# A transformer block with a new order of stages: weights split in the fill, first expert products between the last exponentials

### What does this kernel compute?

```python
mod = (silu(c) @ wmod).reshape(16, 6, 1, -1)
sa, ca, ga, sb, cb, gb = (mod[:, n] for n in range(6))
ga, gb = (sign(g) * maximum(abs(g), 0.25) for g in (ga, gb))
h = layernorm(x) * (1 + ca) + sa                  # x: 16 batches, 256 rows, 128 wide
x = x + ga * attention(h)                         # 16 heads of 8, rotated q and k, causal softmax
h = layernorm(x) * (1 + cb) + sb
x = x + gb * ffn(h)
# ffn: scores = softmax(h @ gate_w.T); two experts of 8 for a token, weights normalised, a capacity
#      for each expert over all tokens in order; y = sum of weight * (silu(g) * u) @ down, inner 128,
#      plus 2 shared experts without a weight
```

### What was edited?

The expert weights are loaded raw into the buffers of the exponentials (`probs`) during setup and split from there, so that batch 0's exponentials wait for the split. Stages `h1`, `h1_high` and `h1_low` of batch 0 are issued in setup. The constant ones of `k_apart` come with its clearing instead of by DMA. Heads are taken in another order, so that the four heads read by one partition lie together in `qk_rows` (4 KB instead of 1 KB). The input of batches 4 to 15 is loaded batch by batch. The gates are broadcast behind batch 1's keys in the DMA issue order. The value products of a batch are three stages instead of five. The first four experts of the first group use one pair of PSUM banks (0 and 1), and may stand ahead of the last batch's exponentials, which use banks 2 and 3. All times in the table are new, and batches and groups at both ends have shifts of their own.

```diff
-NP = 5
+NP = NU // 2
 NL = 2
 NQ = 3
+EARLY = 4
...
-        put_ones.0 -106.23, put_ones.1 3.38, put_gates 3.43, load_gates 19.33, put_ones.2 19.43""",
...
+    ("act", "once"): """
+        clear_v.2 -137.46, clear_k.0 -129.09, w_high.0 -101.42, w_high.1 -96.06, clear_v.3 -91.55,
+        get_first -89.77, clear_k.1 -75.57, load_down -71.47, clear_k.2 -60.54, w_high.2 -56.71,
+        w_high.3 -46.42, w_high.4 -27.15""",
...
+    ("sp", "once"): """
+        put_gates -100.64, load_gates -43.65""",
...
+    ("dve", "prepare"): """
+        stats 0.00, norm 11.50, h1_low 28.90, rope.0 34.53, rope.1 35.56""",
...
+    ("pe", "first"): """
+        gu.0 349.53, gu.1 354.70, gu.2 356.77, gu.3 358.33""",
...
+SHIFTS = {
+    ("sp", "move"): {0: -100.8, 1: -73.15, 2: -48.26, 3: -32.84, 12: -0.5, 13: 3.94, 14: 12.43, 15: 62.5},
+    ("dve", "prepare"): {0: -100.94, 1: -86.28, 2: -71.73, 3: -41.24, 12: 0.92, 13: -0.57, 14: 3.37, 15: 9.42},
...
+    ("pe", "weigh"): {0: -32.54, 1: -31.54, 2: -15.08, 3: -2.93, 12: 1.69, 13: 9.18, 14: 12.1, 15: 14.08},
...
+    ("pe", "first"): {0: -46.37, 1: 0.07, 6: 8.99, 7: 47.5},
...
+    ("pe", "experts"): {0: -31.52, 1: 0.03, 6: 44.55, 7: 116.81},
...
-        for entry in filter(None, plan.get(engine, "").split(",")):
-            stage, time = entry.split()
-            due += [(float(time) + period * n, stage, n) for n in range(count)]
...
+def expert_banks(s):
+    return 0 if s < EARLY else s % 2
+def banks_freed(s):
+    return max([p + 1 for p in range(max(s - 2, 0), s) if expert_banks(p) == expert_banks(s)], default=0)
...
-    qk_rows = nc.dram_tensor("qk_rows", [B, P, 4, S], F32, kind="Internal").ap()
+    qk_rows = nc.dram_tensor("qk_rows", [B, 2, 2, P, S], F32, kind="Internal").ap()
...
-        k_apart = [sb(f"k_apart{n}", [P, NA, NG, S], F32R) for n in range(NQ)]
+        k_apart = [sb(f"k_apart{n}", [P, NG, NA, S], F32R) for n in range(NQ)]
...
+        qk_weights = wqkv_sb[:, 0:2 * D].rearrange("p (j a r) -> p j r a", j=2, a=NA)
...
+        def q_slot(b, slot):
+            return q_all[b % NQ][W * slot:W * slot + W, :, :].bitcast(F32), rows_of(b, slot // 2, 0)
+        def k_slot(b, slot, g):
+            at = W * slot + DK * g
+            return k_apart[b % NQ][at:at + DK, g, :, :].bitcast(F32), rows_of(b, slot % 2, 1)[DK * g:DK * g + DK]
...
+        raw_part = lambda n: probs[n // 2][:, N * (n % 2):N * (n % 2) + N]
...
-            sp.dma_start(x_all[:, 4 * NT:, :], tiles[:, 4 * NT:, :]).then_inc(x_rest, 16)
+            for n in range(0, PARTS, 2):
+                cols = slice(n * N, min(n + 2, PARTS) * N)
+                sp.dma_start(probs[n // 2][:, 0:cols.stop - cols.start], wgu[:, cols]).then_inc(w_loaded[n // 2], 16)
+            def load_x(b):
+                if b + 4 < B:
+                    part = slice(NT * (b + 4), NT * (b + 5))
+                    sp.dma_start(x_all[:, part, :], tiles[:, part, :]).then_inc(x_rest[b % 4], 16)
...
-            def put_ones(_, n):
-                sp.wait_ge(ones_made, 1)
-                sp.wait_ge(k_clear[n], 1)
-                sp.dma_start(k_apart[n][KS:KM, :, :, :].rearrange("r a g q -> r a (g q)").bitcast(F32),
-                             max_ones.unsqueeze(1).to_broadcast([2 * NG, NA, NG * S])).then_inc(ones_put[n], 16)
...
-                    sp.dma_start(qk_rows[b, :, 2 * s:2 * s + 2, :], hilo[:, s, :, :].bitcast(F32)).then_inc(stored, 16)
-            def rows_of(b, lo, j):
-                return qk_rows[b].rearrange("(a r) (s j) q -> r a s j q", a=NA, s=2)[:, :, lo, j, :]
+                    sp.dma_start(qk_rows[b, s].rearrange("j p q -> p j q"), hilo[:, s, :, :].bitcast(F32)
+                                 ).then_inc(stored, 16)
             def get_q(b):
                 if b >= NQ:
                     sp.wait_ge(exp_scores, NR * (b - NQ + 1))
                 if b == 0:
                     return
-                for slot, lo in enumerate((0, 0, 1)):
-                    if slot % 2 == 0:
-                        sp.wait_ge(lo_stored if lo else hi_stored, 16 * (b + 1))
-                    sp.dma_start(q_all[b % NQ][W * slot:W * slot + W, :, :].bitcast(F32), rows_of(b, lo, 0)
-                                 ).then_inc(q_loaded[b % NQ], 16)
+                sp.wait_ge(hi_stored, 16 * (b + 1))
+                for slot in (0, 1):
+                    sp.dma_start(*q_slot(b, slot)).then_inc(q_loaded[b % NQ], 16)
             def get_k(b):
+                sp.wait_ge(hi_stored, 16 * (b + 1))
                 if b < NQ:
                     sp.wait_ge(k_clear[b], 1)
                 else:
                     sp.wait_ge(exp_scores, NR * (b - NQ + 1))
-                for slot, lo in enumerate((0, 1, 0) if b else (0, 1)):
-                    sp.wait_ge(lo_stored if lo else hi_stored, 16 * (b + 1))
+                for slot in (0, 2):
                     for g in range(NG):
-                        at = W * slot + DK * g
-                        sp.dma_start(k_apart[b % NQ][at:at + DK, :, g, :].bitcast(F32),
-                                     rows_of(b, lo, 1)[DK * g:DK * g + DK]).then_inc(k_loaded[b % NQ], 16)
+                        sp.dma_start(*k_slot(b, slot, g)).then_inc(k_loaded[b % NQ], 16)
+                if b == 0:
+                    return
+                sp.wait_ge(lo_stored, 16 * (b + 1))
+                for g in range(NG):
+                    sp.dma_start(*k_slot(b, 1, g)).then_inc(k_loaded[b % NQ], 16)
+                sp.dma_start(*q_slot(b, 2)).then_inc(q_loaded[b % NQ], 16)
...
+            def ones_rows():
+                ones = cleared[KS:KM, :].rearrange("r (g q) -> r g q", g=NG)
+                pool.wait_ge(zeros_made, 2)
...
+            ones_rows()
+            pool.wait_ge(ones_made, 1)
...
-                g.tensor_tensor(wgu_lo[:, columns(part)], h2T,
+                g.tensor_tensor(wgu_lo[:, columns(part)], raw_part(part),
...
             def clear_k(_, n):
-                s.activation(k_apart[n][:, :, :, :].rearrange("p a g q -> p (a g) q"),
-                             zeros.unsqueeze(1).to_broadcast([P, NA * NG, S]), ACT.Copy).then_inc(k_clear[n], 1)
+                act.wait_ge(ones_made, 1)
+                rows = cleared[:, :].rearrange("p (g q) -> p g q", g=NG)
+                s.activation(k_apart[n][:, :, :, :], rows.unsqueeze(2).to_broadcast([P, NG, NA, S]), ACT.Copy
+                             ).then_inc(k_clear[n], 1)
             def clear_v(_, n):
                 s.activation(v_ones[n][:, :, :, :].rearrange("p t (c h) w -> p (t c) (h w)", h=DK),
                              zeros.unsqueeze(1).to_broadcast([P, NT * H // DK, S]), ACT.Copy).then_inc(v_clear[n], 1)
-            clear_k(0, 0)
+            clear_v(0, 0)
+            clear_v(0, 1)
...
-                    act.wait_ge(pv_done, NP * (b - 1) + min(u, NP - 1) + 1)
+                    act.wait_ge(pv_done, NP * (b - 1) + u // 2 + 1)
+                elif half == 0 and u < NU // 2:
+                    act.wait_ge(w_lo_done, min(2 * u + 2, PARTS))
                 elif half == 0 and u == NU - 1:
                     for n in range(NQ):
-                        act.wait_ge(ones_put[n], 16)
+                        act.wait_ge(k_clear[n], 1)
...
-            def w_load(_, part):
-                if part:
-                    act.wait_ge(w_lo_done, part)
-                else:
-                    act.wait_ge(mod_ready, 1)
-                s.dma_start(h2T, wgu[:, columns(part)]).then_inc(w_loaded, 16)
             def w_high(_, part):
-                act.wait_ge(w_loaded, 16 * (part + 1))
-                s.activation(wgu_hi[:, columns(part)], h2T, ACT.Copy).then_inc(w_hi_done, 1)
+                act.wait_ge(w_loaded[part // 2], 16)
+                s.activation(wgu_hi[:, columns(part)], raw_part(part), ACT.Copy).then_inc(w_hi_done, 1)
...
+            h1(0)
+            h1_high(0)
...
+            rows = lambda t: t.rearrange("p (j r a) -> p j r a", j=2, a=NA)
+            for j, raw in enumerate((qk_weights, rows(wturn_sb[:, :]))):
+                dve.wait_ge(wqk_hi_done, j + 1)
+                v.tensor_tensor(rows(wqk_lo[:, j, :]), raw, rows(wqk_hi[:, j, :].bitcast(F32)), ALU.subtract
+                                ).then_inc(wqk_lo_done, 1)
             dve.wait_ge(rope_turned, 1)
             v.tensor_copy(rope_tab[:, :, :].rearrange("p j q -> p (j q)"), ps_t[:, :]).then_inc(rope_ready, 1)
-            v.tensor_copy(gate_raw, ps_o[0:B, P:P + D]).then_inc(mod_stored, 1)
-            for j, raw in enumerate((wqkv_sb[:, 0:2 * D], wturn_sb[:, :])):
-                dve.wait_ge(wqk_hi_done, j + 1)
-                v.tensor_tensor(wqk_lo[:, j, :], raw, wqk_hi[:, j, :].bitcast(F32), ALU.subtract
-                                ).then_inc(wqk_lo_done, 1)
-            dve.wait_ge(rope_ready, 1)
             def h1_low(b):
                 dve.wait_ge(h1_hi_done, b + 1)
                 if b > 0:
                     dve.wait_ge(qk_ready, 2 * b)
```

(181 more changed lines are left out.)

103 lines of the change are left out of this document (50 added, 53 removed), and 2 rows, old and new, of the table SHIFTS.

### Where does the old version spend its time?

One profiled execution on the slowest core, in us unless ns is written; L12 is line 12 of the kernel. 1 busy time (PEld: TensorE's weight loads), 2 busy tenths in 40 slices (PEclk: granted clock), 3 DMA queues, 4 the chain that ended last, 5 costly groups with the idle time before them and its releaser, 6 DMA issues.

```text
span 481.6 us, 9195 instructions
## 1 busy us (share of the span) xinstructions
PE 454.9 (94%) x3028; PEld 313.8 (65%) x3058; DVE 343.1 (71%) x805; ACT 259.5 (54%) x489; POOL 353.3 (73%) x393
## 2 busy tenths in 40 slices
PE   3498999999999999999999899999999999999996
PEld 3454677666776677766667577666666666666673
DVE  4668988889988988888878646556565656565432
ACT  7452777776777777777777653323333232323231
POOL 4742888887988778887678988686868686868353
PEclk9999999999999999999999999999999999999999
DMA  6568334333533323433330040405050505050501
GB/s 196 160 148 207 92 122 125 106 109 96 149 121 106 114 78 124 125 104 102 93 99 19 5 176 0 176 1 197 0 200 0 199 1 199 1 197 1 197 1 44
DMA packets 37111, 50.45 MB, mean 105 GB/s; under 512 B 5192, under 2 KB 29800, under 8 KB 36040
## 3 DMA queue, kind: packets, MB, share of 16 engines
q1 hardware_dynamic: 35608, 47.37, 31.1%
q10 hardware_dynamic: 1456, 2.49, 1.8%
HBM read 38.30 MB, written 10.63 MB: 102 GB/s over the span
## 4 chain that ended last, share of the span: by engine, by line
PE 86%; DVE 6%; POOL 2%; DMA 2%; SPq 2%; issue 2%; ACT 1%; ACTq 0%; DVEq 0%
PE ps_b L1234 14%; PE ps_o L1145 10%; PE ps_s L1091 10%; PE ps_s L1038 8%; PE ps_s L1040 8%; PE ps_s L1039 8%; PE ps_s L1125 5%; PE ps_s L1089 5%; PE ps_s L1129 3%; DVE mx L857 2%; PE ps_t L1158 1%; PE ps_t L1173 1%; PE ps_t L1102 1%; PE ps_a L1189 1%; POOL ex L557 1%
## 5 line engine op out<-in xcount | busy, mean ns | idle before, releaser
L857 DVE TENSOR_REDUCE mx<-ps_s 128x2 f32<-128x512 f32 (+1 forms) x192 | 125.9, 683 | 25.7 <-PE ps_s L1091 23.8
L668 ACT ACTIVATE probs<-ps_s 128x512 f32<-128x512 f32 x192 | 108.5, 594 | 43.6 <-PE ps_s L1125 25.8
L576 POOL TENSOR_TENSOR v_ones<-v_ones,k_apart 128x512 f32<-128x512 f32 x64 | 84.6, 1326 | 46.6 <-DVE v_ones L993 45.9
L735 ACT ACTIVATE turned<-ps_s 128x512 f32<-128x512 f32 x80 | 47.9, 599 | 103.7 <-PE ps_s L1040 103.6
L993 DVE TENSOR_TENSOR v_ones<-turned,ps_s 128x512 f32<-128x512 f32 x80 | 54.7, 683 | 63.6 <-PE ps_s L1040 47.3
L1091 PE MATMUL ps_s<-k_apart,q_all 96*128 96x512 f32 x192 | 95.3, 515 | 0.9 <-DVE mx L857 0.5
L534 POOL TENSOR_SCALAR_AFFINE_SELECT probs<-probs 128x512 f32<-128x512 f32 (+1 forms) x96 | 75.4, 797 | 25.6 <-ACT probs L668 24.9
L1234 PE MATMUL ps_b<-v_ones,wd_sb 128*128 128x512 f32 x160 | 76.5, 592 | 0.0
L487 POOL TENSOR_SCALAR q_late<-q_all,own 104x512 fp32r<-104x512 f32 x32 | 50.5, 1589 | 4.8 <-DMA q_all<-mT 4.8
L1145 PE MATMUL ps_o<-probs,v_ones 128*32 128x128 f32 (+1 forms) x1024 | 51.6, 330 | 1.4 <-POOL probs L534 1.4
L1089 PE MATMUL ps_s<-mask_q,ident_b 128*128 128x256 bf16 (+1 forms) x162 | 49.3, 304 | 1.4 <-DVE mx L857 0.6
(11 more groups left out here) (171 smaller groups left out, 847.0 us busy)
## 6 DMA issues: line engine op xcount, KB each, us to landing
k_apart<-comb_rows SPq DMA_DIRECT2D x8, 2048.0 KB, 7.3
qk_rows<-hilo SPq DMA_DIRECT2D x32, 256.0 KB, 2.3
k_apart<-qk_rows SPq DMA_DIRECT2D x188, 32.0 KB
q_all<-qk_rows SPq DMA_DIRECT2D x45, 128.0 KB, 2.8
k_late<-qk_rows SPq DMA_DIRECT2D x48, 64.0 KB, 2.1
out<-x_all SPq DMA_DIRECT2D x8, 256.0 KB, 2.3
wmod_sb<-in_wgu ACTq DMA_DIRECT2D x5, 256.0 KB, 3.4
q_all<-mT SPq DMA_DIRECT2D x64, 8.0 KB
```

Of the source, the lines that this page charges most:

```text
L576: g.tensor_tensor(h, h, w.rearrange("i (t e p) -> i e t p", t=T, e=E)[:, k - NSH], ALU.mult).then_inc(hid_weighed, 1)
L668: s.activation(probs[u][:, 512 * half:512 * half + 512], ps_s[2 + r % 2][:, :], ACT.Exp, scale=SCALE).then_inc(exp_done, 1)
L857: v.reduce_max(mx[:, 1 if heads == 2 else 0, NG * a + head:NG * a + head + heads], ps_s[r % 2][:, :].rearrange("p (g q) -> p g q", g=heads ...
```

### How long did it take before?

| what | before |
|---|---|
| time, median of 3 (lowest, highest) | 485.07 us (483.35, 486.59) |
| the profiled execution's own time, and its span | 483.38 us, 481.6 us |
| TensorE busy | 454.9 us (94%) |
| TensorE weight loads | 313.8 us (65%) |
| VectorE busy | 343.1 us (71%) |
| ScalarE busy | 259.5 us (54%) |
| GpSimd busy | 353.3 us (73%) |
| DMA packets, those under 2 KB, MB | 37111, 29800, 50.45 |
| chain that ended last: TensorE, VectorE, GpSimd, DMA | 86%, 6%, 2%, 2% |
| granted TensorE clock over the span | 0.998 |

### What did the forecast say?

The prediction took TensorE to bound the kernel, busy 454.9 of 481.6 us. From 485.1 us it subtracted 3 (fill), 2.8 (dropped fillers) and 1 (filled gaps) to reach 478.3 us, with 472 to 484 in 8 of 10 cases.

### Faster or slower?

New time over old: 1.0291, so slower.

The changed kernel takes 498.75 us (median of 4 runs, 497.03 to 501.02) against 484.41 us for the kernel before (4 runs, 483.35 to 486.59). The ratio is 1.0291, with a 95% interval of 1.0246 to 1.0336: slower by 14.3 us, outside the forecast range and on its other side. The profiled execution took 497.03 us, its span is 494.9 us.

What follows compares the result with a forecast made beforehand.

Steps and rivals of the forecast that it cites:

- the sum for the handover: Where the last batch hands over to the experts: 2.8 us from dropped filler products plus about 1 us from filled gaps.
- 13 filler products of 0.215 us dropped: Before the last batch's exponentials: the new order drops all 13, as expert products come first, 2.8 us.
- about 1 us of gaps filled: Handover: TensorE is idle 2.25 of 25 us; expert products between the exponentials should fill about 1 us.
- TensorE is full in the steady state: Steady state and experts: TensorE full before and after, its products the same, so fewer waits bring nothing.
- The fill was booked with 3 us: Fill: about 1 us for batch 0's low half, 2 to 3 us for an earlier first score; 3 us booked.
- the low half of its h: Fill, batch 0: the change fixes the low half of h, whose wait was the largest; about 1 us gained.
- The filler products ahead of it: Fill: twelve filler products ahead of the first score, 3.63 us on the chain; an earlier first score gains 2 to 3 us.
- The way named as the strongest to the other side: Batches 0 to 2: weight splits and coarser value-product waits outweigh the gains, about 488 us; slower by over 1% 0.08.

### Why was the prediction wrong?

The forecast was 478.3 us, from a handover that gains 3.8 us and a fill that gains 3, and a middle that neither gains nor loses. Measured were 498.75 us. About half of the 14.3 us over the kernel before arises at the handover and half in the middle, and the fill gave next to nothing.

**The largest single cause is ScalarE's table loads at the handover: 7.1 us of the 14.3.** The step that failed is the sum for the handover, which put ScalarE's side at nothing. The changed kernel lets silu of the first four experts run between the exponentials of the last batch. Each change of function loads a table, 1.28 us; between 240 and 310 us seven loads stand where one stood. With silu replaced by the exponential in those four, and nothing else changed, the kernel took 491.67 us instead of 498.75. The forecast counted what the early expert products do for TensorE (13 filler products of 0.215 us dropped, about 1 us of gaps filled) and never asked which function ScalarE has to run behind each of them. As far as TensorE's gaps go, that sum was sound: without the loads its idle time from 265 to 300 us is 0.7 us, 1.6 less than before the change. What the dropped filler products gave, no run shows by itself. The Trainium skill gives the rule on its page "ScalarE: Activation LUTs", in the section "Table sets: the hidden batching unit": batch the activation calls by set; it also says that cheap functions, copy among them, appear in every set. The trace agrees in both halves: loads stand between silu and exp, and none for the copies among them.

**The step that TensorE is full in the steady state, so that fewer waits bring nothing there, looked at one side only.** A TensorE that is full can be emptied by a new order. From 60 to 265 us its idle time went from 2.4 to 9.8 us. The same code with the old table of times has 1.2 us there, so this comes with the new order of stages and not with the code alone. One part of it can be followed: the new order puts two score products of the next batch ahead of the turn of the maxima, so that the stores and loads on one DMA queue, which begin with the turn, have less work to hide behind. From the turn of batch 4 to the first score product of batch 6 TensorE had 15.0 us of work before the change and 12.1 us after it, and then waited 2.25 us for queries (behind the turns of batches 5 to 10: 14.9 to 15.0 us of work before, 13.3 to 13.8 after); the last load is issued 12.3 and 12.2 us after the turn. With four of the key loads left out the waits for queries fell from 4.8 to 0.5 us and the time by 2.0 us, or by 2.3 us where the table loads were out too, neither clear of the noise of the runs. Moving the turn forward instead took away the query waits as well, but brought 11.7 us of waits for VectorE's negated maxima and 6.75 us of time. So moving or shortening one stage does not give the old pace back: where one wait goes, another comes. What makes up the rest of the middle, some 5 us, stays open.

**The fill was booked with 3 us and gave at most 0.6 us.** TensorE's idle time up to 60 us fell by 1.4 us, from 17.6 to 16.2, but the turn of batch 1's maxima came only 0.6 us earlier (54.93 instead of 55.53), with a few stages now behind it that stood ahead of it. Batch 0's came 3.0 us later (44.64 instead of 41.63): the low half of its h came 0.9 us earlier, as forecast, but the new order puts batch 2's projection ahead of its first score, which moved from 30.64 to 34.3 us. The filler products ahead of it stayed; on the chain they take this long after the change, against 3.63 us before:

```profile
31.63 2.78 PE ps_o L1191 x12
```

Most of the idle time won went into slower products. Batch 2's projection now runs from 27.85 to 31.4 us, while the products still start at half pace, one every 0.21 us; before the change it ran from 36.24 us on, one every 0.12 us. The start times of two neighbours show it, first after and then before:

```profile
28.23 0.41 PE L1162 MATMUL ps_b<-h_lo,wqk_hi 128*128 128x256 f32 x1
28.45 0.41 PE L1163 MATMUL ps_b<-h_hi,wqk_lo 128*128 128x256 f32 x1
```

```profile
36.43 0.28 PE L1039 MATMUL ps_b<-h_lo,wqk_hi 128*128 128x256 f32 x1
36.55 0.28 PE L1040 MATMUL ps_b<-h_hi,wqk_lo 128*128 128x256 f32 x1
```

By an estimate from these rows the twelve products cost 1.1 us more there, and the four behind them 0.4 us more (1.05 us against 0.61).

**The way named as the strongest to the other side was not the one that came.** It had the weight splits and coarser waits delay batches 0 to 2, to 488 us. Something of it exists: with the new code under the old order, where the five splits stand on GpSimd ahead of batches 1 and 2, the kernel took 489.45 us, 4.5 over the kernel before, with about 2.4 us of its longer span lost by the turn of batch 12's maxima and the rest at the handover. In the changed kernel the splits stand in other places and not on the chain up to 60 us, and the coarser waits of the value products do not show (a single wait for a mask, 1.9 us, at the handover, gone with the table loads).

The parts: 7.1 us table loads; 6.7 us left over the kernel before once they are out (491.67 less 484.95). In the profiled executions these are 6.6 us of span: 7.2 us more of idle time in the middle and 0.7 us more behind 300 us, 2.7 us less in the fill and at the handover, and 1.4 us more of busy time. That busy time grew at all is a part nobody forecast: the 13 filler products are gone, 2.8 us by the forecast's price, so the other products take about 4 us longer, an estimate. The slow projection in the fill is 1.5 us of that. Some of the rest lies with the second pass of scores, whose 256 products are busy 54.2 us in this kernel, 48.2 us in the kernel before and 48.6 us in the new code under the old order; these sums also count overlap with neighbours, and the reason stays open.

### What carries over to other kernels?

Before moving work of one engine between stages of another, write down which function every engine behind it must run: an order that closed TensorE's gaps at the handover made ScalarE switch tables six times. And a full engine is no proof that the order around it has room: count the work between a stage that starts a round trip through DRAM and the stage that needs its end, and compare it with the trip's length, in the old order and in the new.

When a new timetable comes together with new code, the first experiment is the new code under the old timetable; here it cleared the code of the loss in the middle at once.

### What did the runs show of the hardware?

A switch of tables costs 1.28 us from row to row here and nothing more that the trace shows: silu ends at 277.44, the load runs from 277.46 to 278.74, the exponential starts at 278.75. The Trainium skill's page "ScalarE: Activation LUTs", section "What ACT_TABLE_LOAD costs", has the same load, about 1283 ns, and puts a drain of about 1380 ns beside it; by that page's figures the six would be some 16 us, an estimate. Here the measurement decides: six rows of 1.28 us, 7.7 us, and no drain shows.

In the fill the granted clock and the pace of the products part. From 20 to 24 us the changed kernel has a granted clock of 0.50 and the kernel before 1.00, and yet 256 columns of the projection come every 0.21 us in both, against 0.12 us in the middle of the changed kernel. So both run at half pace there, at the lower of the clock's two levels (1.2 of 2.4 GHz) by the pace of the rows, and the lower number alone is no cost of the change. With the turn moved forward and exponentials in place of silu the granted clock is 1.00 from 27 to 31 us, and there too the products come every 0.21 us. The half pace itself does cost time where the new order puts more products into it, as with batch 2's projection, from 27.85 us. Two executions of the changed kernel with a mean of 0.98 and 0.993 had the same span, 494.9 us.
